# Two attention stages of a one-core kernel written out tile by tile, without loops and without separate semaphore instructions

### Which function is being tuned?

```python
x = x + L0_xattn(layernorm(x), ctx, ctx, ...)   # 16 heads of 8, softmax over the 64 keys
x = x + L0_ffn(layernorm(x), ...)               # MoE: 16 experts, top 2, capacity 640, silu(gate) * up, down
x = x + L1_xattn(layernorm(x), ctx, ctx, ...)   # 16 heads of 64, softmax over the queries (axis=2), / sqrt(64)
x = x + L1_ffn(layernorm(x), ...)               # 128 -> 512 -> 128, weights rounded to three values,
                                                # activations rounded to 8 bits, gelu between
```

### Which lines change?

`turns` makes a loop only where it is asked to. `phase2` asks for it on each engine; `phase1` and `phase3` no longer have a loop, so all their steps are written out and all awaited values are constants. Every call of `alone` in `phase1` and `phase3` is taken out, and the semaphore `passed` with it. The operations, the tiles and their order stay as they are.

```diff
-def turns(eng, total, back, ahead, body, unroll, buffers):
+def turns(eng, total, back, ahead, body, unroll, buffers, looped=False):
     first = back + 4
-    steady = max(0, (total - ahead - first) // unroll)
+    steady = max(0, (total - ahead - first) // unroll) if looped else 0
...
 # phase2, on sync, tensor, scalar and vector
-            turns(pe, NS, BACK, AHEAD, turn, U, R)
+            turns(pe, NS, BACK, AHEAD, turn, U, R, looped=True)
...
 # phase1 and phase3: each such call, on tensor, gpsimd and vector, for instance
                     v.wait_ge(ds2_done, t + 1)
                     ge(v, st[p], ts.lap(RES) * 16)
-                    alone(v, passed)
                     v.scalar_tensor_tensor(y[p][:, :], ps_w[:, P:2 * P], ds2[p][:, :], mid(x_all, t), ALU.mult, ALU.add).then_inc(y_done, 1)
...
                     for k in range(2):
-                        alone(g, passed)
                         g.indirect_dma_start(...)
```

More of the change, by code:

```diff
@@ L265, in phase1 @@
         g_step, start_step, rs_step = sem("g_step"), sem("start_step"), sem("rs_step")
-        passed = sem("passed")
         n2, nn = sb("p2_n2", [P, 2, E]), sb("p2_nn", [P, E])
@@ L825, in turn @@
                     sp.dma_start(xe[p][:, :], xbuf[bass.ds(rows(ts), P), :]).then_inc(x_ld[p], 16)
-            turns(sp, NS, BACK, AHEAD, turn, U, R)
+            turns(sp, NS, BACK, AHEAD, turn, U, R, looped=True)
         @block.gpsimd
@@ L886, in turn @@
                     act.activation(xT[p % 4][:, :], ps_x[p % 2][:, 0:P], ACT.Copy).then_inc(xT_done, 1)
-            turns(act, NS, BACK, AHEAD, turn, U, R)
+            turns(act, NS, BACK, AHEAD, turn, U, R, looped=True)
             for p in range(R):
@@ L950, in turn @@
                     remap(ts.const)
-            turns(v, NS, BACK, AHEAD, turn, U, R)
+            turns(v, NS, BACK, AHEAD, turn, U, R, looped=True)
 def phase3(nc, NT, ctxT_in, keep, ybuf, out):
@@ L1062, in turn @@
                     ge(pe, sub_done, 2 * t)
-                    alone(pe, passed)
                     for c in range(HP):
```

### Where does the old version spend its time?

How to read it: one execution, slowest core, us unless ns; L and a number is a source line. 1 busy time by engine, 2 the same in 40 slices (tenths; PEclk the granted TensorE clock), 3 DMA queues, 4 the chain that set the end, 5 groups by cost and what they waited for, 6 DMA issues and landing times. The chain is left out here.

```text
span 865.8 us, 26661 instructions
## 1 busy us (share of the span) xinstructions
PE 675.8 (78%) x8394; PEld 550.5 (64%) x8395; DVE 638.0 (74%) x1918; ACT 548.7 (63%) x1250; POOL 459.8 (53%) x613
## 2 busy tenths in 40 slices
PE   0588787687696305888948999999989898999975
PEld 0577666566575203666737777778767776887863
DVE  5589999999999436433446678888688787888883
ACT  0789886876784102455635577776767676677767
POOL 3334375565665651000026677777757676777550
PEclk9999998998988556899978999999999999999985
DMA  6650010111000011233420000000000000000000
GB/s 177 187 196 22 20 38 29 33 32 30 30 23 16 31 36 53 77 95 99 123 62 26 21 20 26 24 21 24 28 24 19 20 25 23 19 22 27 12 9 15
DMA packets 52220, 39.31 MB, mean 45 GB/s; under 512 B 7192, under 2 KB 48792, under 8 KB 51736
## 3 DMA queue, kind: packets, MB, share of 16 engines
q1 hardware_dynamic: 35216, 24.07, 9.5%
q0 software_dynamic: 4096, 8.40, 3.2%
q10 hardware_dynamic: 12808, 5.65, 2.4%
HBM read 25.38 MB, written 12.71 MB: 44 GB/s over the span
## 5 line engine op out<-in xcount | busy, mean ns | idle before, releaser
L493 POOL TENSOR_TENSOR p_pr<-p_pr,p_rc 128x512 f32<-128x512 f32 x64 | 67.6, 1060 | 66.4 <-DVE p_rc L620 65.5
L441 ACT ACTIVATE p_qm<-ps_q,p_bqm,cst 128x128 f32<-128x128 f32 x256 | 92.7, 467 | 0.8
L1125 PEld LDWEIGHTS p_w<-l_wo,p_oT 128*128 128x128 f32 x512 | 64.6, 204 | 38.7 <-issue 37.1
L1217 POOL DMA_INDIRECT p_gy<-slots_out,p_idx x64 | 67.0, 1047 | 36.2 <-POOL p_idx L1214 26.5
L504 POOL DMA_INDIRECT slots_in<-p_x2k,p_idx x64 | 64.4, 1006 | 38.1 <-POOL p_idx L501 27.3
L1125 PE MATMUL p_w<-l_wo,p_oT 128*128 128x128 f32 x512 | 69.2, 292 | 14.9 <-DVE p_y L1389 14.9
L1248 POOL TENSOR_TENSOR p_vd<-p_vd,l_bv 128x1024 f32<-128x1024 f32 x32 | 75.5, 2358 | 0.0
L320 PE MATMUL ps_s<-p_kb,p_qm 128*128 128x128 f32 x512 | 74.5, 308 | 0.3
L843 PE MATMUL p_psg<-gu,p_xT 128*128 x160 | 59.1, 454 | 17.4 <-issue 13.2
L320 PEld LDWEIGHTS ps_s<-p_kb,p_qm 128*128 128x128 f32 x512 | 71.4, 223 | 1.1 <-issue 0.7
L1118 PE MATMUL p_r<-l_wv,p_cT 128*128 128x512 f32 x128 | 65.9, 627 | 7.5 <-DVE p_kb L1300 7.4
(11 more groups left out here) (207 smaller groups left out, 1908.1 us busy)
## 6 DMA issues: line engine op xcount, KB each, us to landing
p_xe<-slots_in SPq DMA_DIRECT2D x80, 64.0 KB, 1.8
slots_out<-p_ye ACTq DMA_DIRECT2D x80, 64.0 KB, 1.6
p_cT<-in_ctx_twice SPq DMA_DIRECT2D x32, 128.0 KB, 2.1
x_all<-in_x SPq DMA_DIRECT2D x8, 256.0 KB, 6.2
p_cT<-in_ctx_turned SPq DMA_DIRECT2D x32, 64.0 KB, 1.8
out_x<-p_y SPq DMA_DIRECT2D x32, 64.0 KB, 1.5
slots_in<-p_zeros SPq DMA_DIRECT2D x1, 1024.0 KB, 5.1
gu<-in_L_ffn_gate_w SPq DMA_DIRECT2D x1, 1024.0 KB, 6.5
```

Source lines behind the costliest of these rows:

```text
L441: last = act.activation(qm[p][:, :, j, :], ps_q[:, 0, :].rearrange("p (b s) -> p b s", b=2), ACT.Identity, bias=bqm[:, j:j + 1], scale=mas ...
L493: g.tensor_tensor(probs, probs, rc[p][:, 8 * b:8 * b + 8].unsqueeze(2).broadcast_to([P, 8, S]), ALU.mult).then_inc(pr_done, 1)
L1125: last = pe.matmul(ps_w[:, 0:D], oT[p][:, c, :, :], wo[:, c, :], start=(c == 0), stop=(c == HP - 1))
L1217: g.indirect_dma_start(gy[p][k][:, :], None, ybuf, bass.IndirectOffsetOnAxis(ap=idx[p][:, k:k + 1], axis=0)).then_inc(got[p], 16)
```

### How long did it take before?

| what | value |
|---|---|
| median of 3 runs | 867.46 us (866.61 to 867.82) |
| profiled execution, its own time | 867.66 us |
| profiled execution, its span | 865.8 us |
| instructions | 26661 |
| TensorE matmul busy | 675.8 us, 78% |
| VectorE busy | 638.0 us, 74% |
| ScalarE busy | 548.7 us, 63% |
| GpSimd busy | 459.8 us, 53% |
| instruction queues (two DMA queues) | 46 + 54 packets, 0.75 + 0.44 MB |

### What was predicted before the run?

TensorE was taken to set the last stage's pace, VectorE to be almost fully busy in the first attention stage's loop. 867.5 - 12 (back edges) - 5 (semaphore instructions) - 2.5 (first stage) = 848 us, range 841 to 856.

### What happened to the run time?

New time over old: 0.9587, so faster.

The changed kernel takes 830.60 us, median of 5 runs (829.40 to 832.35); the kernel before, in the same runs, 866.93 us (866.12 to 867.82). The ratio is 0.9587 (95% interval 0.9568 to 0.9606). The forecast was 848 us, with a range down to 841.

What follows compares the result with a forecast made beforehand.

Steps and rivals of the forecast that it cites:

- Back edges of the last stage: Last stage, second attention with feed-forward: removing all loop back edges saves 12 us, some 11.5 plus about 0.7 entering the loop.
- The rival, that longer code stops TensorE as it is brought in: Last stage: fetching longer code stops TensorE 3.5 us for each of seven four-tile groups, about 873 us; slower given 0.06.
- Back edges there hide almost wholly, and little is left to gain: 1 us: First attention stage, looped stretch: VectorE is busy 58.13 of 60 us, so removing back edges gains only 1 us.
- Its tail, in which GpSimd issues scatters one behind the other: Tail of the first attention stage: the change should give 1 to 2 us there.
- A third to a half of the gap goes, 0.2 us on some 28 tiles: 5 us: Last stage: without semaphore instructions, TensorE's 0.54 us wait a tile for VectorE's residual line shrinks, saving 5 us.
- the straight pace: Last stage, TensorE's output-projection line in the straight part: four tiles take 46.07 us, 11.52 us a tile.

### Why the prediction missed the size

The direction was right, and the time lies 17.4 us below the forecast (848.0 - 830.6). The main cause of the miss is the first attention stage: the forecast gave it 2.5 us, and it became 13.8 us shorter, because VectorE's normalisation had been held up in the loop by a multiply on GpSimd (998 ns each, 330 ns written out). The second is the last stage, with 24.2 us instead of 17. The causes of the 36 us are separated by stage and by part. With the loops alone taken out the kernel took 845.4 us, so they are worth about 20 us, and the semaphore instructions the other 15. By the profiled executions the loops gave 11.0 us in the first attention stage and 10.5 us in the last stage, the semaphore instructions 2.8 and 13.7 us, of which the 2.8 us are about what two executions of the same code differ by (1.8 and 2.7 us in two stages).

**Back edges of the last stage (the jumps back to the top of the loop): right.** The forecast took 12 us for them, and taking the loops out shortened that stage by 10.5 us. In the timeline of the kernel before, VectorE stands still at the end of each of the three laps behind which another follows, for 3.43 to 3.56 us:

```profile
723.10 0.18 DVE L1422 BATCH_NORM_AGGREGATE p_mv<-p_st 128x2 f32<-128x6 f32 x1 [0.27 <-DVE p_st L1420]
726.83 0.69 DVE L1294 TENSOR_REDUCE p_mx<-p_s 128x8 f32<-128x512 f32 x1 [3.56 <-issue]
```

The written-out tiles have no such stop. The Trainium skill, "Runtime: NRT & Kernel Launch", section "Instruction fetch mechanics", says that a branch taken out of the two blocks at hand stalls for a fetch, while straight code is fetched ahead; that fits, but no run here shows the fetch itself.

**The rival, that longer code stops TensorE as it is brought in: did not happen.** The output projections of the changed kernel step by 11.15 to 11.26 us from 566 to 756 us, with 0.29 MB more of instructions fetched.

**"Back edges there hide almost wholly, and little is left to gain: 1 us" in the first attention stage: wrong, and the largest miss.** The stops at the ends of laps are indeed small there, 0.29 and 0.32 us on VectorE. What failed is the step from VectorE being busy 58.1 of 60 us to there being nothing left to gain: that time was taken as work. Part of it was waiting inside instructions: `p_x`, `p_oh` and `p_mm` on VectorE do not run beside GpSimd's multiply, and where they begin too late they last until it has ended. The normalisation `p_x` follows the reciprocal that releases GpSimd. In nine of the twelve tiles of the loop it began 0.28 to 0.31 us behind the start of that reciprocal instead of 0.12, and ended 0.08 to 0.10 us behind the multiply; its mean was 998 ns instead of 330 to 340. The later start goes with the loop's register operations: in those nine tiles two of them stand between the reciprocal and `p_x` (40 and 57 to 64 ns), and in the other three, where only one does, `p_x` began 0.14 to 0.16 us behind the reciprocal and was not held. Taking out these operations alone was not tried. Taking out the loops alone brought `p_x` to 335 ns, and the stage gained 11.0 us. Two runs show that the place of `p_x` against that reciprocal, and not the loop as such, is the cause. With the loops kept and `p_x` merely moved ahead of that reciprocal, the kernel went from 865.4 to 853.5 us, and the stage gained 14.3 us, as much as from the whole change (13.8). In the changed kernel, one semaphore instruction ahead of `p_x` made its start 0.11 us later, and brought 7.7 us back. The Trainium skill, "SBUF — State Buffer", section "Who interferes with whom", states a rule that would give the reason: VectorE's two-port modes, and its operations with two SBUF inputs where GpSimd reads SBUF, use ports that it shares with GpSimd under an exclusive lock, and whoever issues first keeps them for a whole instruction. This case's rows agree as to VectorE (0.34 us free, 1.10 us held); which port it is they do not show, and of GpSimd held up they show little (1.08 instead of 1.04 us). The order of the recorded starts does not settle who is held: with that semaphore instruction `p_x` is recorded 0.05 us ahead of the multiply, and is held.

Not all of the stage's 11.0 us is from collisions. `p_x` gave 9.3 us of busy time and `p_mm` 1.7, `p_oh` took 2.6 more: 8.4 us net. The cause of the rest, some 2.6 us, stays open; it too is of the size by which two executions of the same code differ.

**Its tail, in which GpSimd issues scatters one behind the other, "1 to 2 us": somewhat too large.** From the start of the last `p_x` to the first load of the experts it is 35.8 us before and 35.0 after, 0.8 us less.

**"A third to a half of the gap goes, 0.2 us on some 28 tiles: 5 us" for the semaphore instructions of the last stage: right mechanism, too small.** The whole gap went. The forecast also misread it: the 0.54 us that it called a wait of straight code was measured at 758 us, still in the last lap of the loop, which runs to about 770 us; written-out tiles of the same kernel, at 781 and 793 us, wait 0.40 us:

```profile
781.34 2.02 PE L1125 MATMUL p_w<-l_wo,p_oT 128*128 128x128 f32 x16 [0.40 <-DVE p_y L1389]
```

The step of 11.52 us that the forecast took as the straight pace is right even so: with the loops out it is 11.53 us. VectorE's run from the second mixing `x_all` to the residual `p_y` can be compared without the loop. The timeline with the loops out and the semaphore instructions kept:

```profile
699.92 0.34 DVE L1290 SCALAR_TENSOR_TENSOR x_all<-p_gy,w_all,x_all 128x128 f32<-128x128 f32 x1
...
701.10 0.35 DVE L1389 SCALAR_TENSOR_TENSOR p_y<-p_w,p_ds,x_all 128x128 f32<-128x128 f32 x1
```

In the changed kernel:

```profile
755.12 0.34 DVE L1272 SCALAR_TENSOR_TENSOR x_all<-p_gy,w_all,x_all 128x128 f32<-128x128 f32 x1
...
755.93 0.35 DVE L1363 SCALAR_TENSOR_TENSOR p_y<-p_w,p_ds,x_all 128x128 f32<-128x128 f32 x1
```

The run took 1.18 us and takes 0.81, and more such instructions stood ahead of it. TensorE no longer waits there, and its step falls from 11.53 to about 11.22 us, by 0.31 us where the forecast had 0.2. From the first store to the last that is 9.2 us (325.7 us with the loops alone out, 316.5 us now). The other 4.5 us came before the first store, which the forecast did not count at all: 81.0 us from first gather to first store with the instructions, 76.5 us without. With VectorE's instructions of that stage put back alone, the kernel took 842.3 us, 11.7 us more; what is left of the stage's 13.7 us, about 2 us, would be GpSimd's and TensorE's, and is too small to be told from that difference between two executions.

### What carries over to other kernels?

A busy engine is not always a working one: before a bound is read from a busy share, compare the mean time of an operation across its forms and stages. An operation that lasts three times as long in one place may have been held there by another engine, as `p_x` was here. Where VectorE releases GpSimd and then goes on with an operation that cannot run beside it, try that operation ahead of the release: here the exchange of two lines gave 12 us without any unrolling. Whether it would still gain something in the changed kernel, where `p_oh` takes 927 ns, is not shown. And count an instruction that only adds to a semaphore as time on its engine wherever a run of short operations ends in something that the bounding engine waits for: here such instructions on VectorE cost about 12 us in the last stage.

### What did the runs show of the hardware?

- A shift of 0.11 us in one VectorE operation's start cost 0.83 us on that tile (0.34 to 1.17 us). GpSimd's multiply loses far less when VectorE is first: 1.08 us instead of 1.04 in the tile shown, 1.24 us in every fourth tile of the changed kernel.
- The back edge of the loop kept VectorE idle for 3.43 to 3.56 us in the last stage; in the first stage a lap's end shows only 0.29 and 0.32 us ahead of VectorE's first operation. Why the two differ stays open.
- Four semaphore instructions stand between the starts of `x_all` and `p_y`; in written-out code the stretch is 0.37 us shorter without them, about 0.09 us for each. In the loop, with register operations among them as well, it took 1.35 to 1.52 us instead of 1.18.
